# Two chunks later for the small weights and for the first image's stages in a fused non-local and attention kernel

## The chip, the cores and the metric

The kernel runs on all 8 cores of one Trainium2 chip. The time is the device time of the slowest core, in microseconds (us); lower is better.

## The reference

Two layers follow each other on x of shape 4 x 256 x 64 x 64. The first is a non-local block without a softmax, with batch normalisation over all images, so each core needs statistics of all four images. The second is attention with max-pooled keys and values.

```python
# layer 0, n = 4096
theta_x = einsum('ic,bcn->bni', theta_w, xf) + theta_b
phi_x = einsum('ic,bcn->bin', phi_w, xf) + phi_b[None, :, None]
g_x = einsum('ic,bcn->bni', g_w, xf) + g_b
f = einsum('bni,bim->bnm', theta_x, phi_x) / n
y = einsum('bnm,bmi->bni', f, g_x)
wy = einsum('ci,bihw->bchw', w_w, y) + w_b[None, :, None, None]
x = batch_norm(wy) * gamma + beta + x
# layer 1
theta = conv1x1(x, theta_w, theta_b)
phi = maxpool2(conv1x1(x, phi_w, phi_b))
g = maxpool2(conv1x1(x, g_w, g_b))
attention = softmax(einsum('nid,ndj->nij', theta, phi), axis=-1)
out = conv1x1(einsum('ncj,nij->nci', g, attention), out_w, out_b)
return gamma * out + x
```

## The kernel before

The product f times g needs only the 256 x 256 Gram matrix of x of each image, so every core first streams the transposed x of all four images in 32 chunks of 512 columns (8 for each image, 512 KB each) through a ring of 8 buffers. ScalarE rounds a chunk to its high part, VectorE forms the low part, and TensorE adds it to the Gram matrix. After the last chunk of an image come five small dependent stages (SYM, TEE, KAY, ZEE, COV), one behind each of the next chunks on TensorE (chunks 9 to 13 for image 0), and two chunks later in the order of ScalarE and VectorE. Six small weights that these stages need (6, 128, 128.5, 64, 256 and 64 KB) are issued one by one behind chunks 6 to 11, in the queue that carries x. TensorE's SYM of image 0 waits for all six. The chunk order `n` is the same on all engines and sets the order of their work; the attention part begins after the 32nd chunk.

Of the kernel before, what the change touches and what calls it, by code (L numbers as in the profile page):

```python
# [14 lines left out]
B, C, HW = 4, 256, 4096  # L15
# [3 lines left out]
NC = HW // CH  # L19
# [21 lines left out]
XTR = 6  # L41
X_LOADS = {20: 0, 22: 1, 24: 2, 26: 3, 27: 4, 28: 5, 30: 6, 31: 7}
X_SPLITS = {19: (0,), 21: (1,), 23: (2,), 27: (3,), 29: (4,), 30: (5,), 31: (6, 7)}
EARLY_CONSTS_FROM, LATE_CONSTS_FROM = 6, 16
HALVED = 3
WARM = 2
WARM_COLUMNS = 448
FIRST_STAGE, STAGE_STEP = 1, 1
LEAD = 2
OWN_Y_EARLY = {30: 0, 31: 1}  # L50
LATE_SPLITS = 24
# [36 lines left out]
SYM, TEE, KAY, ZEE, COV, STAGES = 0, 1, 2, 3, 4, 5  # L88
# [10 lines left out]
def nonlocal_then_attention(nc, xT_in, x, wpT, wgtT, wtb, wwT, ww, w1T, woT, bgB, cols, eye, out):  # L99
    with ExitStack() as ctx:  # L100
# [218 lines left out]

        def stages_at(n):  # L320

            return [(b, stage) for b in range(B) for stage in range(STAGES) if NC * (b + 1) + FIRST_STAGE + STAGE_STEP * stage == n]


        def own_bank(t):
# [131 lines left out]
        def _(act):  # L457
            def gram_out(b):
                act.wait_ge(gram_mm, NC * (b + 1))
                if b >= 2:  # L460

                    act.wait_ge(mid_ev, DVE_RESULTS * (b - 2) + 1)
                for m in range(KT):
                    ins = nc.scalar.activation(hl[:, b % 2, m], gram_bank(b, (GRAM_A, GRAM_B)[m])[:, 0:SYMW], ACT.Copy, scale=1.0 / HW)
                ins.then_inc(gram_hl, 1)

            def image_out(b, stage):

                if stage == TEE:
                    act.wait_ge(theta_mm, b + 1)  # L470
                    nc.scalar.copy(r_s[:, :, 0:DV], psum[:, 0, 0:C].rearrange("p (k n) -> p k n", k=KT)).then_inc(theta_out, 1)  # L471
                elif stage == KAY:
                    act.wait_ge(s_theta_mm, b + 1)
                    if b >= 1:
                        act.wait_ge(z_cols, b)
                    nc.scalar.copy(st_s[:], psum[:, 0, C:C + P + NX]).then_inc(s_theta_out, 1)  # L476
                elif stage == ZEE:
                    act.wait_ge(mid_mm, STAGES * b + ZEE + 1)
                    nc.scalar.copy(z_s[:, 0:DV], psum[:, 1, 0:DV]).then_inc(z_out, 1)
# [22 lines left out]
            for n in range(NP):  # L502
                if n < HALVED:
                    for h in range(2):
                        act.wait_ge(xin_first[n][h], 16)
                        nc.scalar.copy(xT_hi(n)[:, half(h)], xt_in[:, n, half(h)]).then_inc(tr_hi, 1)
                    continue
                act.wait_ge(xin[n % XRING], chunk_in(n))
                if n >= XTR:

                    act.wait_ge(gram_mm, n - XTR + 1)
                nc.scalar.copy(xT_hi(n), xt_in[:, n % XRING]).then_inc(tr_hi, 1)  # L512
                if n % NC == FIRST_STAGE and n > NC:
                    gram_out(n // NC - 1)
                for b, stage in stages_at(n - LEAD):
                    image_out(b, stage)
                    if (b, stage) == (0, COV):
                        own_v_out()
                    if (b, stage) == (1, COV):
                        own_a_out()  # L520
                for p in X_SPLITS.get(n, ()):
                    split_hi(p)
# [156 lines left out]
        def _(pe):  # L679
# [111 lines left out]
            for n in range(NP):  # L791
                gram(n)
                for b, stage in stages_at(n):
                    image_product(b, stage)
                    if (b, stage) == (0, COV):
                        own_v()
                    if (b, stage) == (1, COV):
                        own_a()
                if n in OWN_Y_EARLY:
                    own_y(OWN_Y_EARLY[n])  # L800
# [289 lines left out]
        def _(dve):  # L1090
# [9 lines left out]
            def gram_sum(b):  # L1100
                dve.wait_ge(gram_hl, b + 1)
                s, low = s1[:, b % 2], hl[:, b % 2]
                stt(s[:, 0], gram_bank(b, GRAM_C)[:, 0:SYMW], 1.0 / HW, low[:, 0], ALU.mult, ALU.add)
                stt(s[:, 1, P:SYMW], gram_bank(b, GRAM_A)[:, SYMW:SYMW + P + 2], 1.0 / HW, low[:, 1, P:SYMW], ALU.mult, ALU.add)
                cp(s[:, 1, 0:P], low[:, 1, 0:P]).then_inc(gram_ev, 1)
                if b == 0:
                    dve.wait_ge(signs_set, 1)
                dve.wait_ge(gram_ev, b + 1)
                for k in range(KT):
                    ts(r_s[:, k, DV:DV + NX], signs[:], s[:, k, C:C + 1], None, ALU.mult)  # L1110
# [47 lines left out]
            for n in range(NP):  # L1158
                b, c = divmod(n, NC)
                if n < HALVED:  # L1160
                    for h in range(2):
                        dve.wait_ge(tr_hi, 2 * n + h + 1)
                        tt(xT_lo(n)[:, half(h)], xt_in[:, n, half(h)], xT_hi(n)[:, half(h)], ALU.subtract).then_inc(tr_lo, 1)
                    continue
                dve.wait_ge(tr_hi, split_through(n))
                tt(xT_lo(n), xt_in[:, n % XRING], xT_hi(n), ALU.subtract).then_inc(tr_lo, 1)  # L1166
                if b >= 1 and c == FIRST_STAGE:
                    gram_sum(b - 1)
                for done, stage in stages_at(n - LEAD):
                    image_result(done, stage)  # L1170
                    if (done, stage) == (0, COV):
                        own_v_lo()
                if n == LATE_SPLITS:
                    dve.wait_ge(consts_late, 16 * len(late_consts))
                    then(ts(gwo[:], wo_s[:], vc[:, V_G:V_G + 1], None, ALU.mult))
                    then(cp(woh[:], gwo[:]))
                    tt(wol[:], gwo[:], woh[:], ALU.subtract).then_inc(wo_done, 1)
                for p in X_SPLITS.get(n, ()):
                    split_x(p)
# [260 lines left out]
```

## Time and profile before

| | before |
|---|---|
| median of 3 runs | 182.54 us (181.69 to 182.62) |
| the profiled execution's own time | 183.45 us |
| its span, first to last instruction, slowest core (1) | 181.5 us |
| spans of the 8 cores | 179.3 to 181.5 us |
| TensorE (PE) busy | 170.6 us, 94% |
| VectorE (DVE) busy | 131.3 us, 72% |
| ScalarE (ACT) busy | 107.6 us, 59% |
| GpSimd (POOL) busy | 32.7 us, 18% |
| granted clock of cores 0 to 7 | 1.000, 0.989, 0.997, 0.998, 1.000, 0.997, 0.998, 0.990 |

Two lines of the profile cut the span of core 1 into 40 slices of 4.5 us. Each digit is a share in tenths, of busy time for TensorE and of full speed for the granted clock (PEclk).

```profile
PE   6899969999999999999999999996989999899992
PEclk9999996999999999999999999999999999999999
```

### The profile page before, as it was taken

To read this page: it belongs to the slowest core of one execution; us is meant where nothing else is said; L and a number is where in the kernel's file an instruction comes from. 1 tells how busy PE (TensorE), PEld (TensorE's weight loads), DVE (VectorE), ACT (ScalarE), POOL (GpSimd) and SP (SyncE) were. 2 spreads that over 40 slices of the span, in tenths; PEclk is the share of its full clock that TensorE was granted. 3 is DMA by queue.
4 is the path that set the end of the run, shared out by engine and by line. 5 is a ranking of instruction groups with operands and counts; after the bars stand their busy time and mean duration, and the time that the engine had idled before them with its cause. 6 is when DMAs were issued, how large, how long until landed. Compare 5 with 4: busy or idle time off the path is not lost.

```text
span 181.5 us, 2952 instructions; the slowest of 8 cores (179.3 to 181.5 us)
## 1 busy us (share of the span) xinstructions
PE 170.6 (94%) x1096; PEld 145.6 (80%) x1096; DVE 131.3 (72%) x223; ACT 107.6 (59%) x189; POOL 32.7 (18%) x63
## 2 busy tenths in 40 slices
PE   6899969999999999999999999996989999899992
PEld 2799959999999989999985556783658788688992
DVE  0557538456894879769655789998896999766553
ACT  3555454246725696267628487688988976645210
POOL 2000004000000000000011057000354632743400
PEclk9999996999999999999999999999999999999999
DMA  5999999999999999300284011000000001111023
GB/s 138 258 332 285 322 326 335 334 314 277 329 319 302 311 330 281 124 4 0 67 206 189 4 29 28 9 0 2 5 0 2 0 0 61 58 58 58 24 74 136
DMA packets 11807, 26.91 MB, mean 148 GB/s; under 512 B 1488, under 2 KB 3216, under 8 KB 11792
## 3 DMA queue, kind: packets, MB, share of 16 engines
q1 hardware_dynamic: 11792, 26.72, 46.9%
q8 instruction: 9, 0.15, 0.4%
q14 instruction: 6, 0.05, 0.1%
HBM read 24.32 MB, written 2.10 MB: 146 GB/s over the span
## 4 chain that ended last, share of the span: by engine, by line
PE 57%; DVE 23%; DMA 12%; ACT 4%; issue 2%; SPq 1%; DVEq 0%; ACTq 0%
DMA in_ring<-in_xT 12%; PE psum L701 8%; DVE nmax L1304 7%; PE psum L702 5%; PE psum L703 5%; PE psum L681 5%; PE psum L683 5%; PE psum L682 5%; DVE pT L1321 5%; PE psum L704 3%; PE psum L962 3%; PE psum L733 2%; DVE graw L1291 2%; PE psum L811 2%; PE psum L738 2%; DVE xT L1166 2%
## 5 line engine op out<-in xcount | busy, mean ns | idle before, releaser
L701 PE MATMUL psum<-xT 128*128 128x258 f32 x128 | 45.1, 352 | 3.1 <-DVE xT L1166 2.0
L1166 DVE TENSOR_TENSOR xT<-in_ring,xT 128x1024 fp32r<-128x1024 f32 x29 | 35.0, 1222 | 14.1 <-ACT xT L512 14.1
L702 PE MATMUL psum<-xT 128*128 128x258 f32 x128 | 37.4, 292 | 0.0
L703 PE MATMUL psum<-xT 128*128 128x258 f32 x128 | 37.3, 291 | 0.0
L512 ACT CAST xT<-in_ring 128x1024 fp32r<-128x1024 f32 x29 | 30.1, 1053 | 9.4 <-DMA in_ring<-in_xT 9.4
L701 PEld LDWEIGHTS psum<-xT 128*128 128x128 f32 x128 | 25.5, 199 | 5.2 <-DVE xT L1166 2.8
L704 PE MATMUL psum<-xT 128*128 128x130 f32 x128 | 29.6, 231 | 0.0
L451 POOL TENSOR_SCALAR pT<-expT 128x1024 fp32r<-128x1024 f32 x16 | 21.7, 1356 | 38.0 <-ACT expT L619 38.0
L702 PEld LDWEIGHTS psum<-xT 128*128 128x128 f32 x128 | 25.7, 201 | 0.1
L704 PEld LDWEIGHTS psum<-xT 128*128 128x128 f32 x128 | 25.4, 198 | 0.0
L703 PEld LDWEIGHTS psum<-xT 128*128 128x128 f32 x128 | 25.4, 198 | 0.0
L1321 DVE TENSOR_TENSOR pT<-expT,pT 128x1024 fp32r<-128x1024 f32 x16 | 20.9, 1305 | 5.5 <-POOL pT L451 5.5
L619 ACT ACTIVATE expT<-psum 128x512 f32<-128x512 f32 x32 | 17.5, 598 | 10.1 <-PE psum L962 7.1
L1304 DVE TENSOR_REDUCE nmax<-psum 128x1 f32<-128x1024 f32 x16 | 19.5, 1217 | 2.3 <-PE psum L930 2.3
L600 ACT ACTIVATE psum<-psum,nmax 128x1024 f32<-128x1024 f32 x16 | 17.5, 1095 | 1.7 <-DVE nmax L1304 1.5
L681 PE MATMUL psum<-pT,gT 128*128 128x512 f32 (+1 forms) x40 | 14.1, 352 | 0.6 <-DVE x_own L1255 0.6
L682 PE MATMUL psum<-pT,gT 128*128 128x512 f32 (+1 forms) x40 | 13.9, 348 | 0.0
L683 PE MATMUL psum<-pT,gT 128*128 128x512 f32 (+1 forms) x40 | 13.9, 347 | 0.0
L405 POOL TENSOR_TENSOR z<-st,theta_bias 128x6 f32<-128x6 f32 x4 | 0.8, 198 | 63.6 <-ACT st L476 63.6
L962 PE MATMUL psum<-theta,phi 98*128 98x512 f32 x32 | 10.9, 410 | 1.3 <-DVE gT L1295 0.8
L930 PE MATMUL psum<-phi,theta 96*128 96x512 f32 x32 | 10.8, 419 | 0.5 <-POOL phi L435 0.5
L471 ACT COPY r<-psum 128x256 f32<-128x256 f32 x4 | 1.5, 374 | 15.5 <-PE psum L738 15.5
(190 smaller groups left out, 313.3 us busy)
## 6 DMA issues: line engine op xcount, KB each, us to landing
in_ring<-in_xT SPq DMA_DIRECT2D x29, 512.0 KB, 11.8
x_own<-in_x SPq DMA_DIRECT2D x8, 256.0 KB, 10.3
xl<-in_x SPq DMA_DIRECT2D x8, 256.0 KB, 11.3
x_plain<-in_x SPq DMA_DIRECT2D x8, 256.0 KB, 6.3
in_ring<-in_xT SPq DMA_DIRECT2D x6, 256.0 KB, 5.6
out_y<-x_own SPq DMA_DIRECT2D x6, 256.0 KB, 2.5
out_y<-x_own SPq DMA_DIRECT2D x4, 128.0 KB, 2.0
wgtT<-in_wgtT SPq DMA_DIRECT2D x1, 256.0 KB, 13.2
```

Source lines behind the costliest of these rows:

```text
L451: nc.gpsimd.tensor_scalar(pT[:, s % PRING, 0], expT[:, s % PRING], 1.0, 1.0, ALU.mult, ALU.mult).then_inc(pt_hi, 1)
L512: nc.scalar.copy(xT_hi(n), xt_in[:, n % XRING]).then_inc(tr_hi, 1)
L681: nc.tensor.matmul(o, wh, vh, start=start, stop=False)
L682: nc.tensor.matmul(o, wl, vh, start=False, stop=False)
L683: return nc.tensor.matmul(o, wh, vl, start=False, stop=stop)
L701: nc.tensor.matmul(gram_bank(b, GRAM_C)[:, 0:SYMW], own[:, 0:P], own[:, 0:SYMW], start=first, stop=last)
L702: nc.tensor.matmul(gram_bank(b, GRAM_A)[:, 0:SYMW], low[:, 0:P], own[:, 0:SYMW], start=first, stop=False)
L703: nc.tensor.matmul(gram_bank(b, GRAM_B)[:, 0:SYMW], low[:, P:2 * P], own[:, 0:SYMW], start=first, stop=last)
L704: ins = nc.tensor.matmul(gram_bank(b, GRAM_A)[:, SYMW:SYMW + P + 2], own[:, P:2 * P], own[:, P:SYMW], start=False, stop=last)
L1166: tt(xT_lo(n), xt_in[:, n % XRING], xT_hi(n), ALU.subtract).then_inc(tr_lo, 1)
L1304: nc.vector.tensor_reduce(nmax[:, m % 2, r:r + 1], slot(e), AX.XY, ALU.max, negate=True).then_inc(mx, 1)
L1321: tt(pT[:, s % PRING, 1], expT[:, s % PRING], pT[:, s % PRING, 0], ALU.subtract).then_inc(pt_lo, 1)
```

## The change

`EARLY_CONSTS_FROM` goes from 6 to 8, so the six small weights are issued behind chunks 8 to 13. A new tuple `IMAGE_LATER` moves the five stages of image 0 from chunks 9 to 13 to chunks 11 to 15 on TensorE, and from 11 to 15 to 13 to 17 on ScalarE and VectorE. The other images' stages keep their places.

```diff
-EARLY_CONSTS_FROM, LATE_CONSTS_FROM = 6, 16
+EARLY_CONSTS_FROM, LATE_CONSTS_FROM = 8, 16
 ...
 FIRST_STAGE, STAGE_STEP = 1, 1
+IMAGE_LATER = (2, 0, 0, 0)
 ...
         def stages_at(n):
-            return [(b, stage) for b in range(B) for stage in range(STAGES) if NC * (b + 1) + FIRST_STAGE + STAGE_STEP * stage == n]
+            return [(b, stage) for b in range(B) for stage in range(STAGES) if NC * (b + 1) + FIRST_STAGE + IMAGE_LATER[b] + STAGE_STEP * stage == n]
```

## Rows read from the trace of the kernel before

**Rows 1.** Chain of waits around chunk 9, core 1, then core 0: start us, us, what.
```profile
24.55 1.06 ACT xT L512
...
26.92 0.38 PE psum L701
...
30.25 0.66 PE psum L717 x3
...
26.97 0.39 PE psum L701
...
29.07 0.34 PE psum L717 x3
```

**Rows 2.** Stretch table, 25 to 32 us, core 0, then core 1; columns in first line.
```profile
core 0: us, PE busy (x) PEld busy (x) DVE busy (x) ACT busy (x) POOL busy (x), PEclk, DMA share, GB/s
...
25.00:32.00 7.00, 5.96 (x51) 5.81 (x51) 5.96 (x11) 4.26 (x6) 0.92 (x2) 1.00 1.00 329
...
25.00:32.00 7.00, 5.31 (x33) 5.16 (x32) 5.46 (x11) 4.20 (x6) 2.15 (x2) 0.76 1.00 334
```

**Rows 3.** DMA issues of core 1 up to 45 us: size, median us to landing.
```profile
bgB<-in_bgB SPq DMA_DIRECT2D x1, 64.0 KB, 14.1
```

## Prediction

> Around the change the kernel is bound by the arrival of x. On cores 0 and 1 chunk 9 lands at about 24.6 us, passes ScalarE and VectorE, and TensorE starts its Gram products at 26.97 and 26.92 us [rows 1]. Core 0 stood idle for 1.04 of the 7 us from 25 to 32, core 1 for 1.69, at a granted clock of 0.76 [rows 2]. From there to about 85 us TensorE hardly waits, so what it gains there it should keep.
>
> The work is the same in amount; only its order moves. Before, chunks 9, 10 and 11 and the first two stages between them (their time S) follow 26.97 without a wait. A chunk takes about 1.9 us, so all is done at 26.97 + 5.7 + S. After, no stage stands among them, and chunk 11 has as many bytes of weights ahead of it as chunk 9 had; it lands two chunks later, 1,049 kB at about 330 GB/s [rows 2], or 3.2 us. The total becomes 26.97 + 3.2 + 1.9 + S, 0.6 us earlier. The other cores wait less there, so gain 0.3 to 0.6 us.
>
> Core 1 ran chunk 9 in 3.33 us, where core 0 took 2.10 [rows 1]: its idle time brought the clock down, and it ends 1.5 us behind the median. Its longest wait should shrink by 0.8 us, as two weights fewer stand ahead of chunk 9. If the dip goes too, the slowest core gains nearly 2 us; I count this by half, less for dips elsewhere, which gives 0.8 us in all. The last small weight, issued 14.1 us before it lands [rows 3], stays two chunks behind the stage that needs it, as before.
>
> The strongest way to slower: image 0's last stage now meets image 1's Gram sums on VectorE at chunk 17, and TensorE, left without stage work between chunks 9 and 11, waits in small pieces and loses its clock on some core, as core 1 did; at 1.2 us, its extra time on chunk 9, that gives 183.8 us.
>
> I predict 181.7 us, in 180.7 to 183.0. Faster by over 0.5% has a chance of 0.42, within 0.5% of 0.43, slower by over 0.5% of 0.15.

## The result, and the profile after

| | before | changed |
|---|---|---|
| median, first comparison, 18 runs of each | 182.41 us | 181.38 us |
| lowest and highest | 181.43, 183.8 us | 180.72, 181.8 us |
| the profiled execution's own time | 183.45 us | 181.38 us |
| its slowest core's span | 181.5 us (core 1) | 179.5 us (core 4) |
| TensorE busy on that core | 170.6 us | 169.2 us |

The ratio to before is 0.9945, with a 95% interval of 0.9926 to 0.9965: 1.0 us faster. Two further comparisons of the same pair, told below, gave 0.9986 (0.9967 to 1.0006) and 0.9958 (0.9941 to 0.9976), so the gain is real and its size is nearer to 0.7 us than to 1.0. Executions in which one die of the chip ran over 1% longer than the other at a lower granted clock are left out of the ratios and of every mean span below.

These are the 40 slices of TensorE's busy time and granted clock of the changed kernel's slowest core, as they were shown of before.

```profile
PE   6789999999999989999999998996989999899992
...
PEclk9969999999999999999999999999999999999999
```

The dip that core 1 had near 30 us does not stand here; core 4, the slowest core now, has one near 12 us.

The chain of waits of core 0 after the change (start us, us, what), around chunk 10 and then at the first stage (SYM, x3) of the four images, answers to [rows 1]:

```profile
25.25 1.06 ACT xT L513
...
27.61 0.39 PE psum L702
...
31.62 0.34 PE psum L718 x3
...
47.88 0.34 PE psum L718 x3
...
68.73 0.34 PE psum L718 x3
...
86.90 0.33 PE psum L718 x3
```

Of core 0 before, the same chain at SYM of images 1, 2 and 3 (that of image 0 stands in [rows 1]):

```profile
49.07 0.34 PE psum L717 x3
...
69.92 0.34 PE psum L717 x3
...
88.10 0.33 PE psum L717 x3
```

SYM of image 0 is later by 2.55 us (29.07 to 31.62), as it stands two chunks later, while SYM of images 1 to 3 are earlier by 1.19, 1.19 and 1.20 us. All that this core won was won ahead of 48 us, and nothing was given back. Before, the chain of this core ran through x until chunk 9 entered TensorE at 26.97 us; now the last chunk that TensorE waits for starts at 27.61 us, and as two chunks (4.0 us) lie between there and SYM of image 0, it is chunk 10.

The stretch from 25 to 32 us of cores 0 and 1 after the change, columns as in [rows 2]:

```profile
25.00:32.00 7.00, 6.32 (x54) 6.16 (x54) 4.08 (x6) 4.12 (x4) 0.50 (x2) 1.00 1.01 338
...
25.00:32.00 7.00, 7.00 (x62) 7.00 (x62) 4.49 (x7) 3.33 (x4) 0.49 (x2) 1.00 1.01 343
```

Core 1, which had 1.69 us of idle time and a clock of 0.76 there, has no idle time and the full clock. The widest view is the stretch from 20 to 34 us of all eight cores: PE busy is the number behind "14.00,", and what lacks to 14.00 is idle time. Before:

```profile
core 0: us, PE busy (x) PEld busy (x) DVE busy (x) ACT busy (x) POOL busy (x), PEclk, DMA share, GB/s
20.00:34.00 14.00, 12.94 (x110) 12.64 (x109) 9.60 (x15) 6.15 (x10) 0.92 (x2) 1.00 1.00 331
...
20.00:34.00 14.00, 12.31 (x93) 12.16 (x93) 8.02 (x13) 5.69 (x7) 2.15 (x2) 0.88 1.00 333
...
20.00:34.00 14.00, 13.17 (x114) 13.02 (x113) 9.51 (x15) 6.14 (x10) 2.30 (x2) 1.00 1.01 336
...
20.00:34.00 14.00, 13.01 (x110) 12.68 (x109) 9.61 (x15) 7.02 (x10) 0.50 (x2) 1.00 1.00 336
...
20.00:34.00 14.00, 13.53 (x114) 13.15 (x113) 9.58 (x15) 6.39 (x9) 0.49 (x2) 1.00 1.00 328
...
20.00:34.00 14.00, 13.33 (x112) 12.95 (x112) 9.22 (x15) 6.91 (x9) 0.49 (x2) 1.00 0.99 332
...
20.00:34.00 14.00, 13.06 (x111) 12.79 (x110) 9.62 (x15) 6.80 (x9) 1.53 (x2) 1.00 1.01 327
...
20.00:34.00 14.00, 14.00 (x121) 13.90 (x121) 9.67 (x15) 7.29 (x10) 0.49 (x2) 1.00 0.99 330
```

The changed kernel, same stretch and columns:

```profile
20.00:34.00 14.00, 13.32 (x115) 13.16 (x113) 9.05 (x13) 7.73 (x9) 0.50 (x2) 1.00 1.01 333
...
20.00:34.00 14.00, 14.00 (x122) 14.00 (x121) 9.68 (x14) 7.71 (x9) 0.49 (x2) 1.00 1.01 332
...
20.00:34.00 14.00, 14.00 (x122) 14.00 (x121) 9.82 (x14) 7.70 (x9) 0.50 (x2) 1.00 1.00 331
...
20.00:34.00 14.00, 14.00 (x120) 13.92 (x120) 9.53 (x14) 7.53 (x9) 0.49 (x2) 1.00 0.99 333
...
20.00:34.00 14.00, 14.00 (x121) 14.00 (x121) 10.03 (x15) 7.90 (x9) 0.50 (x2) 1.00 0.99 332
...
20.00:34.00 14.00, 13.07 (x112) 12.92 (x112) 9.75 (x15) 7.66 (x9) 0.50 (x2) 1.00 0.99 333
...
20.00:34.00 14.00, 14.00 (x120) 13.87 (x120) 9.38 (x14) 7.90 (x9) 1.52 (x2) 1.00 0.99 334
...
20.00:34.00 14.00, 14.00 (x121) 14.00 (x121) 10.35 (x15) 7.85 (x9) 0.50 (x2) 1.00 0.99 329
```

TensorE's idle time in this stretch has a mean of 0.83 us before and 0.20 us after. Before, seven cores waited, ahead of chunks 7, 8 and 9 and, on cores 4 and 6, for the last weight. After, only cores 0 and 5 waited, 0.68 and 0.93 us ahead of chunk 10; no core waited ahead of chunk 11. These are single profiles, and the one of before is of an execution that took 1.0 us more than the median. In the first 20 us it went from 3.83 to 3.37 us, but there the change does almost nothing, and single profiles of the kernels below scatter from 2.96 to 4.08 us in it.

### The profile page after: what moved, and what is told of

Same layout as the page of the kernel before. It is cut to its first block, busy times and chain, and to the rows that moved or that the text cites. A ratio compares the mean times of both kernels' runs of the same rounds, so it can differ in the third digit from the quotient of the medians.

```text
span 179.5 us, 2952 instructions; the slowest of 8 cores (178.3 to 179.5 us)
## 1 busy us (share of the span) xinstructions
PE 169.2 (94%) x1096; PEld 144.4 (80%) x1096; DVE 131.5 (73%) x223; ACT 108.1 (60%) x189; POOL 31.1 (17%) x63
## 4 chain that ended last, share of the span: by engine, by line
PE 66%; DVE 22%; DMA 4%; ACT 4%; issue 2%; SPq 0%; DVEq 0%; ACTq 0%
PE psum L702 11%; PE psum L703 8%; PE psum L704 8%; DVE nmax L1305 7%; PE psum L682 5%; PE psum L683 5%; PE psum L684 5%; DVE pT L1322 5%; PE psum L705 4%; DMA in_ring<-in_xT 4%; PE psum L963 3%; PE psum L734 2%; DVE graw L1292 2%; PE psum L812 2%; PE psum L739 2%
## 5 line engine op out<-in xcount | busy, mean ns | idle before, releaser
L702 PEld LDWEIGHTS psum<-xT 128*128 128x128 f32 x128 | 25.2, 197 | 4.3 <-DVE xT L1164 2.0
L703 PEld LDWEIGHTS psum<-xT 128*128 128x128 f32 x128 | 25.5, 199 | 0.1
L704 PEld LDWEIGHTS psum<-xT 128*128 128x128 f32 x128 | 25.1, 196 | 0.0
L705 PEld LDWEIGHTS psum<-xT 128*128 128x128 f32 x128 | 25.0, 195 | 0.0
```

The lines of the kernel that those rows point to most:

```text
L702: nc.tensor.matmul(gram_bank(b, GRAM_C)[:, 0:SYMW], own[:, 0:P], own[:, 0:SYMW], start=first, stop=last)
L703: nc.tensor.matmul(gram_bank(b, GRAM_A)[:, 0:SYMW], low[:, 0:P], own[:, 0:SYMW], start=first, stop=False)
L704: nc.tensor.matmul(gram_bank(b, GRAM_B)[:, 0:SYMW], low[:, P:2 * P], own[:, 0:SYMW], start=first, stop=last)
L705: ins = nc.tensor.matmul(gram_bank(b, GRAM_A)[:, SYMW:SYMW + P + 2], own[:, P:2 * P], own[:, P:SYMW], start=False, stop=last)
```

## The experiments

Mean span below is that of all 8 cores over all compared runs of a kernel; it is less blurred than the slowest core's time: the difference of two such means below has a standard error of 0.07 to 0.11 us, and of 0.25 and 0.21 us for the first and the last kernel, of which only two and four executions count. Idle times and starts are from one profile of each kernel. Each kernel is set beside runs of the kernel before on its own chip.

### Weights alone later

```diff
 EARLY_CONSTS_FROM, LATE_CONSTS_FROM = 8, 16
-IMAGE_LATER = (2, 0, 0, 0)
+IMAGE_LATER = (0, 0, 0, 0)
```

> The kernel before with the six small weights issued behind chunks 8 to 13 and image 0's stages left at chunks 9 to 13. Theory of arrival (TensorE is starved by x up to chunk 11, and stages behind chunk 9 need the last weight): the last weight lands about 3.2 us later than before (two chunks of x more ahead of it), where on two cores of the profile before TensorE already waited for it by 0.3 and 0.6 us; TensorE then stands about 3 us ahead of SYM, wins back 0.6 us by earlier chunks, and may lose 1.2 us to the clock: 2 to 4 us slower than before, ratio 1.011 to 1.022. Rival (the place of the weights alone makes the gain, and the stages need not move): ratio 0.994, 1.0 us faster.

Measured: ratio 1.0295 (1.0241 to 1.035), mean span 184.56 us where before had 179.65. The direction is the one expected by the theory of arrival; the size is beyond its 1.011 to 1.022. What TensorE waited for on core 4 from 20 to 60 us (us in total, times, longest us), and the stretches around that wait, with the granted clock as the third number from the right:

```profile
PE psum L718 <- DMA bgB<-in_bgB: 4.4, 1, 4.4
```

```profile
28.00:32.00 4.00, 0.32 (x2) 0.35 (x3) 1.23 (x1) 1.56 (x2) 0.27 (x2) 0.65 0.98 321
32.00:36.00 4.00, 4.00 (x21) 4.00 (x19) 2.12 (x3) 0.00 (x0) 0.23 (x1) 0.50 0.95 322
36.00:40.00 4.00, 4.00 (x36) 4.00 (x36) 0.78 (x3) 1.32 (x2) 0.00 (x0) 1.00 0.98 334
```

The wait for the last weight is 4.4 us here, and 3.3 to 4.4 us over the cores. The clock then stays at 0.50 of full speed, 1.2 GHz, for the 4 us behind it, which is the part that was under-estimated. This fits the Trainium skill ("TensorE: Matmul & The Clock Gate", Part 1), which describes the half-rate clock as the default state that activity releases. So the stages have to move if the weights do.

### Stages alone later

```diff
-EARLY_CONSTS_FROM, LATE_CONSTS_FROM = 8, 16
+EARLY_CONSTS_FROM, LATE_CONSTS_FROM = 6, 16
 IMAGE_LATER = (2, 0, 0, 0)
```

> The kernel before with image 0's stages two chunks later, and the six weights issued behind chunks 6 to 11 as before. Theory of arrival: chunks 10 and 11 land with 64 and 320 KB of weights more ahead of them than in the changed kernel, TensorE has no stage work to fill its wait, and its waits for x between 25 and 33 us are about 1 us longer than in the changed kernel: 0 to 0.6 us slower than before, ratio 1.000 to 1.003, the wait for the last weight (0.3 and 0.6 us on two cores) gone. Rival (the gain comes from the stages' place in the order of the engines, the weights' place is of no account): ratio 0.9945 as the changed kernel.

Measured: ratio 0.9991 (0.9958 to 1.0023), mean span 179.80 us (before 179.65). This speaks against the rival, but its interval touches the changed kernel's, which ran elsewhere, so it was repeated beside it. (Chunk 10 has 192.5 KB more ahead of it than in the changed kernel, not the 64 KB of the expectation.)

### One chunk later, three chunks later

```diff
-EARLY_CONSTS_FROM, LATE_CONSTS_FROM = 8, 16
-IMAGE_LATER = (2, 0, 0, 0)
+EARLY_CONSTS_FROM, LATE_CONSTS_FROM = 7, 16     # three: 9, 16
+IMAGE_LATER = (1, 0, 0, 0)                      # three: (3, 0, 0, 0)
```

> Weights and stages both one chunk later instead of two. Theory of arrival: the gain grows in steps with each chunk that TensorE can take while the stages wait; about half of the 1.0 us, ratio 0.996 to 0.998, and waits for x after 20 us of a mean of about 1.0 us on a core, between 1.3 before and 0.6 after. Rival (it is a matter of whether the granted clock dips, all or nothing): ratio either 0.9945, with no core under 0.993, or 1.000, with the same share of such cores as before.

> Weights and stages both three chunks later. Theory of arrival: four of eight cores of the changed kernel no longer wait between 25 and 32 us, so there is little left to win (0 to 0.3 us), and image 0's last result on VectorE now stands behind image 1's Gram sums and is wanted by image 1's first stage, which may wait 0.3 to 0.7 us: ratio 0.993 to 0.998 to before, so within 0.5 us of the changed kernel. Rival (each chunk of delay frees the same 0.5 us): ratio 0.9915.

Measured: one chunk, ratio 0.9998 (0.9972 to 1.0024), mean span 179.41 us; three chunks, 0.9993 (0.9967 to 1.0019) and 179.01 us; before on that chip 179.65 us. Both ratios missed what the theory of arrival expected, and by themselves they show no gain. The mean spans, 0.24 and 0.64 us shorter, can be set beside the 0.48 and 0.66 us of the changed kernel in the repeats on other chips. The gain flattens: with three chunks the idle time from 20 to 34 us is down to 0.05 us, so nothing is left there. VectorE's pile-up at image 1 shows no wait on TensorE. With one chunk, a ratio of 1.000 and an unchanged share of cores with a dip is what the rival of the clock expected too, so that kernel doesn't decide. Three chunks speak against the rival: 0.64 us less with 23% of the cores under a mean clock of 0.9945, where 20% are before (18% with one chunk).

### The change again, and beside it the weights one chunk earlier

```diff
-EARLY_CONSTS_FROM, LATE_CONSTS_FROM = 8, 16
+EARLY_CONSTS_FROM, LATE_CONSTS_FROM = 7, 16
 IMAGE_LATER = (2, 0, 0, 0)
```

> The changed kernel itself once more, on the chip of the next kernel, so that the two are compared there. Every theory expects the ratio 0.993 to 0.997 to before. Told apart are two ways to get it: a shift of all cores alike (theory of arrival: the mean span of all cores of all runs 0.8 to 1.0 us shorter than that of before, with the same share of cores under a mean clock of 0.9945, about a fifth) or fewer cores with a clock dip (rival: median core unchanged, share of such cores down by half or more).

> The changed kernel with the six weights issued behind chunks 7 to 12 instead of 8 to 13; image 0's stages stay two chunks later. Theory of arrival (bytes ahead of the last chunk that TensorE needs before SYM): chunk 11 has 64 KB more ahead of it than in the changed kernel (0.2 us), where with the weights behind chunks 6 to 11 it had 320 KB more (1.0 us) and the whole gain was gone; chunks 9 and 10 have 128 KB more (0.4 us). All cores' mean span 0.2 to 0.5 us longer than the changed kernel's, ratio to before 0.995 to 0.998. Rival (it is the last weight that comes too late for SYM): the weights are one chunk earlier here, so the time is that of the changed kernel or 0.2 us less, ratio 0.9935 to 0.9945.

Measured: the change 0.9986 (0.9967 to 1.0006), mean span 179.53 us; with the weights one chunk earlier 0.9999 (0.9977 to 1.0021) and 179.88 us; before 180.01 us. The change's gain is smaller here than any theory said, 0.48 us of mean span. The share of cores with a lowered clock is 31% with and without it: a shift of all cores, not fewer dips. Putting 128 KB back ahead of chunks 9 and 10 and 64 KB ahead of chunk 11 cost 0.35 us of mean span, in the 0.2 to 0.5 us of the theory of arrival, though the ratio missed its 0.995 to 0.998; the rival, that the last weight comes too late, expected no loss. The single profiles don't show this loss as idle time from 20 to 34 us: 0.39 us for the change and 0.21 us with the weights one chunk earlier.

### The change, the stages alone, and bytes added, on one chip

The second kernel is the stages alone again. The third is the changed kernel with these lines; the three waits for the weights count two more:

```diff
+                if n in (8, 9):
+                    sp.dma_start((a_s[:], y_plain[:, 0].rearrange("p (k n) -> p k n", k=KT))[n - 8], wgtT).then_inc(consts, 16)
```

> The changed kernel beside the next two kernels, all on one chip. The repeat came out at 0.9986, the first comparison at 0.9945. Theory of arrival: the mean span of all cores 0.4 to 1.0 us shorter than before, ratio 0.994 to 0.998. Rival (the first comparison's gain was chance, there is none): 0.999 to 1.001.

> Image 0's stages two chunks later, the six weights behind chunks 6 to 11 as before, now on one chip with the changed kernel. Theory of arrival: 320 KB more lie ahead of chunk 11, mean span of all cores 0.4 to 1.0 us longer than the changed kernel's and within 0.3 us of before. Rival (the stages' place makes the gain): mean span that of the changed kernel within 0.15 us.

> The changed kernel with the 256 KB weight wgtT loaded two more times behind chunks 8 and 9 (512 KB in all, into space that is free then); the stages stay where the change put them, and the wait for the weights covers the copies. Theory of arrival: chunk 9 lands 0.8 us later, chunks 10, 11 and all behind them 1.6 us later than in the changed kernel; little of that is hidden, because TensorE follows x closely there: mean span 1.0 to 1.7 us longer than the changed kernel's, with PE idle time between 20 and 34 us up by as much, plus 0 to 0.5 us where the clock falls. Rival (TensorE bounds that stretch, x arrives ahead of it): within 0.3 us of the changed kernel.

| kernel | ratio to before | mean span | idle 20 to 34 us, mean of cores |
|---|---|---|---|
| before | 1 | 179.54 us | 0.83 us (first profile) |
| changed | 0.9958 (0.9941 to 0.9976) | 178.88 us | 0.14 us |
| stages alone | 1.0045 (1.002 to 1.007) | 179.86 us | 0.41 us |
| changed, 512 KB added | 1.0093 (1.0063 to 1.0123) | 180.95 us | 1.73 us |

The same stretch of the kernel with the bytes added:

```profile
20.00:34.00 14.00, 11.49 (x84) 11.19 (x84) 7.74 (x11) 5.43 (x7) 0.00 (x0) 0.89 1.00 325
...
20.00:34.00 14.00, 12.27 (x92) 12.12 (x91) 8.09 (x11) 5.82 (x7) 0.00 (x0) 0.88 1.00 331
...
20.00:34.00 14.00, 11.81 (x96) 11.26 (x94) 7.60 (x11) 5.50 (x7) 0.00 (x0) 1.00 0.99 325
...
20.00:34.00 14.00, 13.58 (x113) 13.27 (x113) 7.85 (x12) 6.85 (x8) 0.49 (x2) 1.00 0.99 332
...
20.00:34.00 14.00, 12.61 (x107) 12.33 (x106) 7.48 (x12) 6.35 (x8) 0.49 (x2) 1.00 0.99 330
...
20.00:34.00 14.00, 12.66 (x105) 12.23 (x104) 8.22 (x11) 6.63 (x8) 0.23 (x2) 1.00 0.99 329
...
20.00:34.00 14.00, 11.98 (x99) 11.55 (x99) 8.27 (x11) 6.60 (x8) 0.45 (x2) 1.00 1.00 326
...
20.00:34.00 14.00, 11.76 (x87) 11.45 (x86) 7.45 (x11) 5.97 (x8) 0.00 (x0) 0.89 1.00 326
```

With stages in the same place, the place of the weights alone is worth 0.98 us, and 512 KB ahead of chunks 10 and 11 (256 KB ahead of chunk 9) cost 2.07 us. By the bytes at 330 GB/s 1.6 us were counted, and TensorE's idle time is longer by 1.6 us; the granted clock was 0.88 to 0.89 in this stretch on cores 0, 1 and 7. Not all of that idle time is a wait for x: cores 2, 3, 4 and 6 also waited 1.2, 0.3, 0.3 and 0.6 us for the last weight, which stands behind the added loads too. The rivals are out: the stages' place alone expected at most 0.15 us of difference, and TensorE as the bound at most 0.3 us.

The chunks did arrive as this says. ScalarE takes a chunk first, and on nearly all cores its start on chunks 8, 9 and 11 waited for the load. Its starts in us, mean of the 8 cores:

| kernel | chunk 8 | chunk 9 | chunk 11 |
|---|---|---|---|
| before (first profile) | 21.39 | 23.88 | 27.91 |
| changed (first profile) | 19.85 | 21.95 | 26.59 |
| changed, this chip | 19.98 | 22.33 | 26.71 |
| stages alone, this chip | 21.08 | 23.44 | 27.64 |
| changed, 512 KB added, this chip | 19.93 | 23.68 | 28.72 |

Between the changed kernel and the stages alone on this chip, chunk 9 moved by 1.1 us and chunk 11 by 0.9 us, where the bytes at 330 GB/s give 0.8 and 1.0 us. Chunk 8 moved by 1.1 us, where they give 0.4. A small weight costs more than its bytes: with only the 6 KB one ahead of chunk 8 (the kernel with everything one chunk later, and the changed kernel with the weights one chunk earlier), ScalarE started that chunk at 20.68 and 21.08 us, against 20.00 and 20.17 us on the same chips with no weight ahead of it. So 6 KB, 0.02 us by the count, cost 0.7 and 0.9 us; why was not tested. The weights right behind chunk 8 don't explain it: in the kernel with the bytes added 262 KB stand there, and the chunk started at 19.93 us. Before and after the change the 6 KB weight stands ahead of chunk 9, so the count for chunks 9 to 11 is not touched by it.

## Why the prediction was right, and the steps that were not

The prediction said 181.7 us (180.7 to 183.0) from 182.54, and 181.38 us was measured, against 182.41 of before in that comparison.

**That the arrival of x bounds the kernel there: right.** The main cause of the faster time is that chunks 9, 10 and 11 of x land earlier, as 256.5, 192.5 and 320 KB less of weights lie ahead of them in the queue, while the stages that need those weights stand behind chunk 11. TensorE's idle time from 20 to 34 us fell from a mean of 0.83 to 0.20 us over the cores. The cause is shown by taking the weights' move back: with the stages left late and the weights put back early, the kernel took 1.0045 of the time before (1.002 to 1.007), beside 0.9958 for the change on the same chip, and ScalarE's start on chunk 11 moved from 26.71 to 27.64 us. With 512 KB more ahead of chunks 10 and 11 the kernel took 1.0093. The queue has nothing to spare: from 20 to 34 us the traces show a DMA share of 0.99 to 1.01 and 327 to 336 GB/s on every core. The Trainium skill ("DMA: Bandwidth & Descriptors", Specifications) gives about 358 GB/s as the HBM limit of one core. The traces agree over longer stretches: none of 14 us exceeds 336, and the stretch of 4 us of core 4 shown below has 358, though single slices of 1.1 us of core 1 before reach 373.

**That chunk 11 sets the pace after the change too: wrong.** The sum let TensorE start chunk 11 of the changed kernel as it landed, at 26.97 + 3.2 us on core 0. But TensorE waited ahead of chunk 11 on no core, in that profile and in the profiles of two later comparisons. Core 0 waited last ahead of chunk 10, which started at 27.61 us, and chunk 11 followed without a wait at 29.56 us, 0.6 us before the sum had it; six of the eight cores waited for nothing from 20 to 34 us. With chunk 10 in its place the same working gives 27.61 + 3.8 us against 26.97 + 5.7 us, an estimate of 1.3 us for core 0, and its first stages of images 1 to 3 came 1.19 us earlier.

**The size of the sum, 0.6 us for a core: near, in part by luck.** In two later comparisons of the same pair the mean span of all cores fell by 0.48 and 0.66 us. The bound of chunk 11 was too late for core 0, and most cores had less to win than core 0. With stages and weights moved by one chunk instead of two the mean span fell by 0.24 us, where the same sum gives 0.3; with three chunks it fell by 0.64 us, where the sum gives 0.9, but only 0.05 us of idle time was left from 20 to 34 us, so there was nothing more to win.

**Both parts are needed.** With the weights alone later, the first stage waited 3.3 to 4.4 us for the last one, and the kernel took 1.0295. With the stages alone later there was no gain: 0.9991 (0.9958 to 1.0023) on one chip and 1.0045 on another. That TensorE, without stage work between chunks 9 and 11, has nothing with which to pass the time until they land is argued, not shown: by bytes and rate an estimate gives 0.4 us more than before, and the mean span was 0.15 and 0.32 us longer. Its profiles show waits ahead of chunks 9 and 10 and none ahead of chunk 11, and their idle time from 20 to 34 us, 0.47 and 0.41 us, is under the 0.83 us of the one profile of before, so that comparison of single profiles doesn't settle it.

**The clock term: wrong.** The prediction added 0.2 us because core 1's dip at 27 to 30 us (3.33 us for a chunk, where core 0 took 2.10) might go (core 1 ended 1.6 us behind the median of the eight cores, not the 1.5 us of the prediction). In that one profile it went, but dips stood elsewhere: cores 1 and 7 had one before, cores 2 and 4 after. Core 4, slowest after the change, from 8 to 16 us (the clock is the third number from the right):

```profile
8.00:12.00 4.00, 2.30 (x13) 2.30 (x14) 2.67 (x4) 2.60 (x5) 0.00 (x0) 0.80 1.02 358
12.00:16.00 4.00, 4.00 (x28) 4.00 (x29) 2.45 (x2) 2.92 (x3) 0.00 (x0) 0.77 1.04 338
```

Over many runs the share of cores with a mean clock under 0.9945 is unchanged, 17% before and 19% after on one chip and 31% and 31% on another, and the slowest core lies 0.7 to 0.9 us behind the mean either way. Here the dip stands beside 1.7 us of idle time from 8 to 12 us, at the start of the stream, which the change doesn't touch. The step that counted a vanishing dip by half should have added nothing. Without it the forecast would be 0.6 us; the three comparisons gave 1.0, 0.3 and 0.8 us by their ratios.

**What stays open.** Why the first comparison gave 1.0 us, more than both later ones. Its profile has 0.46 us less idle time in the first 20 us, which the change hardly reaches; a like difference may lie between the chips, but that wasn't tested.

**The ways to slower: neither came.** One was that image 0's last stage, now beside image 1's Gram sums on VectorE, would hold TensorE up. It made TensorE wait nowhere: on core 0 SYM of image 2 follows that of image 1 by 20.85 us before and after. The other was that TensorE, without stage work between chunks 9 and 11, would wait in pieces and lose its clock; the granted clock from 20 to 34 us was 1.00 on all eight cores. The last weight, still two chunks behind its stage, held it for 0.3 and 0.6 us on two cores before and on none in the profile after, but for 0.2 to 0.3 us on three cores in the second comparison and for 0.7 us on one core in the third: it is as tight as it was.

## What to carry to other kernels

When one queue feeds the engine that sets the pace, count the bytes ahead of each chunk up to the point where the engine stops waiting; side loads belong behind that point, and the work that needs them has to move by as much. Divide those bytes by the queue's rate in the trace for an estimate, and take the engine's waits there as the most that can be won. Check small loads in the trace, as one of 6 KB cost 0.7 to 0.9 us here. Ask also which chunk the engine will wait for last once the loads are moved: here it was no longer the one that the sum was built on. A clock dip seen in one profile is no gain to count on: compare the share of cores with a dip over many runs first, and use the mean over all cores where a change is worth less than the scatter of the slowest one.

## What the runs showed of the hardware

With the weights alone later, a wait of 4.4 us on TensorE was followed by 4 us at 0.50 of the full clock, which cost about 2 us on top of the wait: SYM of image 0 was 2.6 us later than before, by the mean of the cores, and SYM of image 1 was 4.4 us later. In a queue at 327 to 336 GB/s a load of 6 KB, issued one chunk earlier, put off the next chunk of x by 0.7 and 0.9 us on two chips. The same pair of kernels differed by 0.3 to 1.0 us in three comparisons, the mean span of the kernel before being 179.54, 179.65 and 180.01 us on three chips.
